# Graph attention with four edge slots per row in 440 tiles, in place of five slots in 362 tiles

## The edit

Rows have four slots and the loop body twelve tiles. The padded edges then fill 440 tiles. VectorE weights all four slots, in two pieces of two slots as before; ScalarE's second exponential and its eight weighting pieces are gone. VectorE's comparison that made the one-hot matrix is gone too; ScalarE makes it as relu(1 - (local - iota)^2), in two instructions, after the mark of absent slots in its step.

```diff
-        s.SL = 5
+        s.SL = 4
...
-        s.MB = 8
+        s.MB = 12
...
                     pool.wait_ge(weighted, 2 * (t - NB + 1))
-                    pool.sem_inc(turns, 1)
-                    pool.wait_ge(weighted_act, t - NB + 1)
...
-                slots = slice(0, EARLY) if first else slice(EARLY, ON_DVE)
+                slots = slice(0, EARLY) if first else slice(EARLY, SL)
...
-                nc.vector.tensor_scalar(onehot[:, u, :], K.iota_f[:], K.local[:, bass.ds(t, 1)], None, ALU.is_equal)\
-                    .then_inc(hot, 1)
...
-                if is_tile(*after(i, u, 2)):
-                    one_hot(*after(i, u, 2))
                 dve.wait_ge(reduced, t + 1)
...
                 nc.scalar.activation(e_ps[u % 2][:], shifted[:, b], ACT.Exp).then_inc(exps, 1)
-                nc.scalar.activation(e_act[:, b], shifted[:, b, ON_DVE:SL], ACT.Exp).then_inc(exps_act, 1)
...
-                for j in range(ON_DVE, SL):
-                    for h in range(H):
-                        last = nc.scalar.activation(ev[u % 2][:, j, h * S.HD:(h + 1) * S.HD],
-                                                    kv[b][:, j, D + h * S.HD:D + (h + 1) * S.HD], ACT.Copy,
-                                                    scale=e_act[:, b, j - ON_DVE, h:h + 1])
-                last.then_inc(weighted_act, 1)
+
+            def one_hot(i, u):
+                t = MB * i + u
+                if has(i, u, MB):
+                    act.wait_ge(summed, t - MB + 1)
+                if has(i, u, 1):
+                    act.wait_ge(hot, t)
+                nc.scalar.activation(square[:], K.iota_f[:], ACT.Square, bias=K.local[:, bass.ds(t, 1)], scale=-1.0)\
+                    .then_inc(squared, 1)
+                act.wait_ge(squared, t + 1)
+                nc.scalar.activation(onehot[:, u, :], square[:], ACT.Relu, bias=one[:], scale=-1.0).then_inc(hot, 1)
...
                     mark_absent(*after(i, u))
+                if is_tile(*after(i, u, 2)):
+                    one_hot(*after(i, u, 2))
                 act.wait_ge(dropped, t + 1)
```

More of the change, by code:

```diff
@@ L508, in build_attention @@
     GATHERS = 16 * SL
-    ON_DVE = SL - 1
     EARLY = 2
@@ L539, in build_attention @@
         shifted = sb("shifted", [P, NB, SL, H], F32)
-        e_act = sb("e_act", [P, NB, SL - ON_DVE, H], F32)
+        square = sb("square", [P, P], F32)
+        one = sb("one", [P, 1], F32)
         esum = sb("esum", [P, NB, H], F32)
@@ L573, in build_attention @@
         shifts = sem("shifts")
-        exps, exps_act = sem("exps"), sem("exps_act")
+        exps, squared = sem("exps"), sem("squared")
         esums = sem("esums")
         weighted = sem("weighted")
-        weighted_act = sem("weighted_act")
         hot = sem("hot")
@@ L685, in _ @@
             nc.vector.memset(pad_bias[:], -(S.V - 0.5) * S.FAR).then_inc(bias_ok, 1)
+            nc.vector.memset(one[:], 1.0).then_inc(bias_ok, 1)
             nc.vector.memset(upto[:, NB - 1, P - 1:P], S.EMPTY).then_inc(first_max, 1)
@@ L693, in shift @@
                 if has(i, u, NB):
-                    dve.wait_ge(exps_act, t - NB + 1)
+                    dve.wait_ge(exps, t - NB + 1)
                 nc.vector.tensor_tensor(shifted[:, b], score[:, b, 0:SL, :],
@@ L713, in sums @@
                     .then_inc(esums, 1)
[L715 to L718, removed]
-                nc.vector.tensor_scalar(onehot[:, u, :], K.iota_f[:], K.local[:, bass.ds(t, 1)], None, ALU.is_equal)\
-                    .then_inc(hot, 1)
-            one_hot(0, 0)
-            one_hot(0, 1)
             def step(i, u):
@@ L784, in attend @@
                     pe.wait_ge(weighted, 2 * t + 2)
-                    pe.wait_ge(weighted_act, t + 1)
                     if has(i, u, 2):
@@ L861, in exponentials @@
                 nc.scalar.activation(e_ps[u % 2][:], shifted[:, b], ACT.Exp).then_inc(exps, 1)
-                nc.scalar.activation(e_act[:, b], shifted[:, b, ON_DVE:SL], ACT.Exp).then_inc(exps_act, 1)
-                act.wait_ge(exps_act, t + 1)
-                if has(i, u, 2):
-                    act.wait_ge(summed, t - 1)
-                for j in range(ON_DVE, SL):
-                    for h in range(H):
-                        last = nc.scalar.activation(ev[u % 2][:, j, h * S.HD:(h + 1) * S.HD],
-                                                    kv[b][:, j, D + h * S.HD:D + (h + 1) * S.HD], ACT.Copy,
-                                                    scale=e_act[:, b, j - ON_DVE, h:h + 1])
-                last.then_inc(weighted_act, 1)
+            def one_hot(i, u):
[8 more added lines that the diff above has]
+                nc.scalar.activation(onehot[:, u, :], square[:], ACT.Relu, bias=one[:], scale=-1.0).then_inc(hot, 1)
             def copy_onehot(t):
@@ L906, in copy_fade @@
                 nc.scalar.activation(fadeT[:, b, :], fade_ps, ACT.Copy).then_inc(fadesT, 1)
-            act.wait_ge(bias_ok, 1)
+            act.wait_ge(bias_ok, 2)
             mark_absent(0, 0)
+            one_hot(0, 0)
+            one_hot(0, 1)
             copy_onehot(0)
```

## The program it belongs to

```python
q, k, v = jnp.split((nodes @ W_qkv).reshape(nV, 8, 96), 3, axis=-1)
scores = jnp.einsum('phi,phi->ph', q[src], k[dst]) / jnp.sqrt(jnp.float32(32))
m = jax.ops.segment_max(scores, src, num_segments=nV)
e = jnp.exp(scores - m[src])
denom = jax.ops.segment_sum(e, src, num_segments=nV)
w = e / denom[src]
wv = w[:, :, None] * v[dst]
att = jax.ops.segment_sum(wv, src, num_segments=nV).reshape(nV, 256)
```

## The kernel as it stood

| | us |
|---|---|
| median of three runs | 3950.26 |
| the profiled execution: time, span | 3943.9, 3942.1 |
| DVE (VectorE) busy | 3198.6 (81%) |
| PE (TensorE) busy | 2884.9 (73%) |
| ACT (ScalarE) busy | 2036.2 (52%) |
| POOL (GpSimd) busy | 1887.4 (48%) |
| from 1200 to 1600 us, in the attention stage: DVE, PE, POOL, ACT busy | 362.03, 305.44, 306.72, 271.53 of 400 |

### One profiled run, no edit

The page is one execution under the profiler, slowest core; times in us unless marked ns, Lnnn a source line. Parts: engine busy times, 40 slices in busy tenths (PEclk is TensorE's granted clock), DMA queues, the critical chain, the costliest instruction groups (busy, mean ns, idle before and its releaser), DMA issues. The chain is left out here.

```text
span 3942.1 us, 71458 instructions
## 1 busy us (share of the span) xinstructions
PE 2884.9 (73%) x15113; PEld 2243.4 (57%) x15113; DVE 3198.6 (81%) x6531; ACT 2036.2 (52%) x8383; POOL 1887.4 (48%) x1919
## 2 busy tenths in 40 slices
PE   1464347777777777777777777777758888988887
PEld 1453335655555555555555556565546676767676
DVE  9999968998999999999999999999955656565554
ACT  2232236666666666666666666666632222222222
POOL 1000057777777777777777777777720000000000
PEclk9766669899999989998899998989968899989899
DMA  3211156666666666666666666666640000000000
GB/s 104 92 62 50 43 165 196 193 196 196 194 195 194 196 196 196 195 196 195 196 196 196 196 196 193 194 196 196 198 109 15 23 19 20 21 18 21 18 21 11
DMA packets 315324, 523.29 MB, mean 133 GB/s; under 512 B 97969, under 2 KB 192290, under 8 KB 314934
## 3 DMA queue, kind: packets, MB, share of 16 engines
q0 software_dynamic: 144800, 409.84, 36.1%
q1 hardware_dynamic: 170262, 111.13, 9.8%
HBM read 551.96 MB, written 33.57 MB: 149 GB/s over the span
## 5 line engine op out<-in xcount | busy, mean ns | idle before, releaser
L660 POOL DMA_INDIRECT big<-kv_rows,att_idx x1810 | 1818.2, 1005 | 988.6 <-issue 517.6
L789 PE MATMUL att_sums_ps<-att_onehot,att_ev 128*128 128x128 f32 x7240 | 1104.0, 305 | 0.5
L789 PEld LDWEIGHTS att_sums_ps<-att_onehot,att_ev 128*128 128x128 f32 x7240 | 966.7, 211 | 41.9 <-issue 11.7
L868 ACT ACTIVATE att_ev<-big,att_e_act 128x32 f32<-128x32 f32 x2896 | 653.3, 308 | 34.9 <-PE att_sums_ps L792 20.2
L734 DVE TENSOR_TENSOR att_prod<-big,att_q_ps 128x1280 f32<-128x1280 f32 x362 | 534.3, 1476 | 57.3 <-DMA big<-kv_rows,att_idx 42.0
L740 DVE TENSOR_REDUCE att_raw<-att_prod 128x40 f32<-128x1280 f32 x362 | 537.7, 1485 | 0.0
L1141 POOL TENSOR_TENSOR mlp_rstd<-mlp_var,mlp_minus_half 125x2 f32<-125x2 f32 x75 | 51.9, 692 | 947.7 <-DVE mlp_var L1179 947.7
L704 DVE TENSOR_TENSOR att_ev<-big,att_e_ps 128x512 f32<-128x512 f32 x724 | 488.1, 674 | 12.4 <-issue 11.1
L837 PE MATMUL att_max_ps<-ident,att_rowmax 128*16 128x128 f32 x362 | 107.0, 296 | 388.2 <-DVE att_rowmax L753 388.1
L837 PEld LDWEIGHTS att_max_ps<-ident,att_rowmax 128*16 128x16 f32 x362 | 33.8, 93 | 518.4 <-issue 494.9
L810 PE MATMUL att_q_ps<-att_q,att_hotT 128*128 128x256 f32 x724 | 287.4, 483 | 1.0 <-ACT att_hotT L877 1.0
(11 more groups left out here) (197 smaller groups left out, 4765.6 us busy)
## 6 DMA issues: line engine op xcount, KB each, us to landing
att_q<-q_rows SPq DMA_DIRECT2D x362, 128.0 KB, 3.4
big<-kv_rows,att_idx POOLq DMA_INDIRECT x1810
kv_rows<-order_qkv SPq DMA_DIRECT2D x48, 256.0 KB, 2.0
mlp_h<-h_rows SPq DMA_DIRECT2D x25, 250.0 KB
mlp_xr<-in_x_dram SPq DMA_DIRECT2D x25, 250.0 KB
out_dram<-mlp_res SPq DMA_DIRECT2D x25, 250.0 KB
big<-in_x_dram SPq DMA_DIRECT2D x6, 1024.0 KB
q_rows<-order_qkv SPq DMA_DIRECT2D x48, 128.0 KB, 1.7
```

The costliest lines, as they stand in the source:

```text
L660: pool.indirect_dma_start(out=kv[b][:, j, :], out_offset=None, in_=K.kv_dram, in_offset=bass.IndirectOffsetOnAxis(ap=idx[:, u, j:j + 1], a ...
L789: nc.tensor.matmul(att_ps[u % 2][:, k, :], ev[u % 2][:, j, k * P:(k + 1) * P], onehot[:, u, :], start=j == 0, stop=j == SL - 1)
L868: last = nc.scalar.activation(ev[u % 2][:, j, h * S.HD:(h + 1) * S.HD], kv[b][:, j, D + h * S.HD:D + (h + 1) * S.HD], ACT.Copy, scale=e_ac ...
```

## Measured

The kernel now needs 6.3% more time.

The changed kernel takes 4196.76 us (median of 4 runs, 4190.95 to 4200.31) against 3949.15 us before on the same chips (4 runs, 3942.21 to 3953.42). The ratio is 1.0627, with a 95% interval of 1.0606 to 1.0649: it is slower by 248 us.

The account below looks back on a forecast made before the run. It took ScalarE's chain to bound each tile at 5.61 us: 440 tiles are 2468 us, plus 126 for turns, 2594 against 2375, about 220 us more. It predicted 4160 us, range 4050 to 4220.

Parts of the forecast that it names:

- GpSimd's floor: Attention stage, gathers on GpSimd: 1760 at 1.30 us take about 2290 us, 85 us less; 5.2 us per tile.
- VectorE's own saving: VectorE, each tile: product and reduction shrink by a fifth, 0.27 us each; weighting keeps two pieces of two slots.
- The comparison that left: VectorE's one-hot, each tile: removing it saves perhaps 0.06 us, as the score waits for the reduction.
- VectorE alone: Attention stage: VectorE's time per tile without waiting for other engines comes to about 5.35 us.
- ScalarE's chain: ScalarE, drop to exponentials: nothing of it is removed; only 0.33 us of slack can go, so 5.61 us per tile.
- 36 loop turns at an estimated 3.5 us add 126: Attention stage, where the loop body starts again: 36 turns at 3.5 us add 126 us to 2468 us.
- The sum of the stage: Attention stage after the change: 2468 us for 440 tiles plus 126 us for turns, 2594 us.
- The stage before: Attention stage before the change: five gathers give 6.56 us per tile, about 2375 us for 362 tiles.
- The way to the other side: Attention stage: drop-to-exponentials chain shortens, longer body hides turns, GpSimd's 5.2 us limits; kernel near 3870 us; faster 0.07.

## Review

### Why the prediction was right, and which of its terms were off

The forecast was 4160 us, with 4050 to 4220 us; the kernel takes 4196.8 us. Direction and range hold; the size of the loss was put at about 210 us and is 248 us. Three words are used below: the drop is VectorE's last step on the maxima of a tile, a quiet tile is the usual distance between two drops inside a loop body, and a turn is the tile in which the loop body starts again.

**The main cause.** The kernel has 440 tiles in place of 362, and a tile became shorter by only 0.58 us, from 6.55 to 5.97 us on average. With five slots put back alone, and everything else of the change kept, the kernel took 3937.8 us, 0.2% less than before. So the moves between engines did not by themselves cost the 248 us; the smaller, more numerous tiles did. To break even, a tile would have had to take 362/440 x 6.55 = 5.39 us, stalls included (the forecast asked for 5.2 us, which is GpSimd's new floor).

**GpSimd's floor, as said.** The forecast had GpSimd as the engine that set the time before, one gather in 1.31 us and five to a tile, and its floor fall to 5.2 us a tile. The changed kernel's gathers still take 1.30 us each, and GpSimd now waits 181 us in 1500 for VectorE to free buffers, where it waited 26 us. The limit that the change relaxes was real, but the next one stood close behind it: VectorE's quiet tile was 5.94 us before against GpSimd's 6.5 us.

**VectorE's own saving, as said.** The product fell from 1475 to 1202 ns and the reduction from 1485 to 1219 ns, with a fifth of their elements gone; the weighting, in two pieces of 674 ns, and the two scans of 0.47 and 0.41 us kept their length. The comparison that left was said to save about 0.06 us, since the score waits for the reduction anyway. From the start of the reduction to the start of the score it was 1.59 us before and is 1.25 us; 0.27 of the 0.34 us are the reduction's, so it saved 0.07 us. VectorE alone was put at about 5.35 us a tile; with the exponentials out of its way it took 5.30 us. The Trainium skill, page "VectorE: DVE Perf Modes", section "The TRN2 errata", gives (N + 151)/0.96 ns for an elementwise addition of two tensors of N elements in 32 bits. By that rule 1280 and 1024 elements take an estimated 1491 and 1224 ns, and the trace agrees within 2% for this multiplication (1475 and 1202 ns). From these two durations alone, an estimated 0.11 us of the instruction does not depend on the elements, and that is paid again in each of the 78 added tiles.

**ScalarE's chain, as said, and slightly too dear.** The forecast was that the chain from the drop to the exponentials keeps its length, because the eight weighting pieces that leave ScalarE stood behind the exponentials, and that it then ends last: 5.61 us a tile. The chain took 3.64 us before and 3.62 us after, VectorE's sum over slots now waits 0.17 us for it in a quiet tile, and such a tile takes 5.53 us. Of the 0.08 us, 0.05 us lie between the sum and the next drop, where the row maximum is 0.04 us shorter (321 to 284 ns); 0.02 us are the chain's, and 0.01 us is the sum's start behind the exponentials, which the forecast had put at 0.04 us and which is 0.03 us. Over 440 tiles this term was 35 us too large. With the same instructions and the exponentials moved ahead of three column updates on ScalarE, the kernel took 4082.5 us, 114 us less, with quiet tiles of 5.30 us. So about 114 of the 248 us were this chain, shown by that run, and the rest is what VectorE itself needs, and the turns.

**The step that was mis-sized: "36 loop turns at an estimated 3.5 us add 126".** The term was meant to hold everything between the quiet tile and the mean tile, and that is 2621.8 us of the stage less 439 distances of 5.53 us, 194 us. Two parts make it up. A turn costs 3.75 us (9.28 against 5.53), and there are 34, 128 us in all. The 126 us of the forecast come close to that by luck: it took 36 turns of 3.5 us. The other 405 tiles average 5.69 us, 0.16 us over the quiet one, another 65 us that the sum left out. The omission began in the forecast's reading of the kernel before: it put all of the 4.9 us that eight tiles lose at the turn, but the turn lost 3.6 us (9.56 against 5.94) and the other seven tiles 0.2 us each. The sum of the stage came to 2594 us and it takes 2622 us: 68 us too little here, 35 us too much in the quiet tile, and 5 us too much because 440 tiles have 439 distances. The stage before was put at 2375 us and took 2367 us.

Before, GpSimd's gathers set the mean and waits of this kind cost nothing as long as they stayed below it (with five slots and the moves kept, quiet tiles rose from 5.94 to 6.14 us and the mean stayed at 6.55 us); with no engine's steady rate above VectorE's chain they all count.

Two stretches of the changed kernel (us; busy time and count of TensorE's matmuls, its weight loads, VectorE, ScalarE and GpSimd; then granted clock of TensorE, share of the DMA engines, GB/s) show where such tiles lie:

```profile
1508.00:1520.00 12.00, 8.98 (x60) 6.46 (x58) 11.45 (x25) 7.28 (x33) 8.87 (x9) 1.00 0.69 194
1544.00:1556.00 12.00, 10.04 (x49) 7.79 (x50) 10.53 (x23) 6.60 (x29) 8.60 (x9) 0.76 0.67 192
```

In the first TensorE is granted its full clock (1.00, 2.4 GHz), and the drops lie 5.53 us apart. In the second it spends part of the time at 1.2 GHz. It holds two distances, 5.72 us at a granted clock of 1.00 still, and then 6.31 us at 0.56. The timeline of the latter has both places at which VectorE waits longer:

```profile
1550.63 1.78 PEld L774 LDWEIGHTS att_sums_ps<-att_onehot,att_ev 128*128 128x128 f32 x8
...
1553.23 0.19 DVE L710 TENSOR_REDUCE att_esum<-att_e_ps 128x8 f32<-128x32 f32 x1 [0.38 <-ACT att_e_ps L846]
...
1554.18 0.42 PE L822 MATMUL att_max_ps<-ident,att_rowmax 128*16 128x128 f32 x1
...
1554.74 0.47 DVE L749 TENSOR_TENSOR_SCAN att_upto<-att_flags,att_upto,att_max_ps 16x128 f32<-16x128 f32 x1 [0.52 <-PE att_max_ps L822]
```

Eight weight loads take 1.78 us there and 0.97 us at full clock; the transpose of the row maxima comes late, and the scan waits 0.52 us for it. ScalarE's chain holds a copy that needs a matmul of TensorE, so it lengthens with it. With the exponentials moved ahead, the chain had slack and the tiles outside the turns averaged 5.38 us at quiet tiles of 5.30 us, half of that excess. Between 1000 and 2440 us the changed kernel has 220 tiles outside the turns. The 146 at a granted clock of 0.99 or more average 5.56 us and the other 74 average 5.95 us, so nine tenths of the excess over 5.53 us lie in tiles at a lowered clock. That the clock is its cause is read from these figures and was not tested by a run of its own.

**The way to the other side did not open.** It needed ScalarE's chain to shorten by itself once ScalarE had less to do. ScalarE's busy time fell, but only its idle time ahead of the next drop grew: that wait is 1.20 us in the changed kernel and was 0.40 us.

**Twelve tiles to a body.** The longer body was part of the change. With 24 tiles to a body the kernel took 4145.6 us, 51 us less than with 12, so fewer turns help. And the one-hot's move to ScalarE, worth nothing in a quiet tile, pays at the turns: with the one-hot back on VectorE alone the kernel took 4280.2 us, 83 us more, with quiet tiles of 5.54 us and a mean turn of 10.95 us in place of 9.28 us.

### What to carry to other kernels

When rows or tiles are made smaller so that the engine that sets the rate gets less work in each, count how many more tiles there are, and ask of every other engine whether its tile shrinks by that ratio too; the work that does not depend on the size, and a chain across engines that keeps its length, become the limit. Work taken from an engine helps only where it stands ahead of the result that others wait for: here the eight instructions that left stood behind the exponentials, and the chain did not shorten, while putting the exponentials ahead of three other instructions was worth 114 us. A saving in the quiet tile is not the mean: take the distances of many tiles, and price what lies above the quiet one by itself.

### What the runs showed of the hardware

The start of a loop body again can cost an engine microseconds in which the profile shows no wait, and for VectorE that cost did not grow evenly with the body. In order of VectorE's operations in one body, waits not counted: 96 (before) stalled it 0.26 us at a turn, 132 (the changed kernel) 0.25 us, 144 (the one-hot back on VectorE) 3.38 and 1.91 us at one turn, 264 (24 tiles) 2.86 us. ScalarE stalled 2.4 to 3.7 us at the turns between 1000 and 2500 us, whichever of these bodies it ran. For the changed kernel:

```profile
1523.49 0.69 DVE L702 TENSOR_TENSOR att_ev<-big,att_e_ps 128x512 f32<-128x512 f32 x1 [0.25 <-issue]
...
1526.39 0.28 ACT L863 ACTIVATE att_hotT<-att_hot_ps 128x128 f32<-128x128 f32 x1 [2.83 <-issue]
...
1530.00 0.19 DVE L710 TENSOR_REDUCE att_esum<-att_e_ps 128x8 f32<-128x32 f32 x1 [3.14 <-ACT att_e_ps L846]
```

ScalarE's stall of 2.83 us comes back as VectorE's wait of 3.14 us for the exponentials. The Trainium skill, page "Runtime: NRT & Kernel Launch", section "Instruction fetch mechanics", says that a taken branch whose target is outside the window of code that the engine holds makes it fetch that code before it can go on. The rows fit: a stall at the turn only, and next to none on VectorE while its body is short. The profile also lists what the queue named "instruction" moved in a whole execution (packets, MB, share). It is shown here for the changed kernel, for the one-hot back on VectorE, and for 24 tiles:

```profile
q14 instruction: 203, 1.66, 0.1%
...
q14 instruction: 372, 3.05, 0.2%
...
q14 instruction: 366, 3.00, 0.3%
```

The first two have 34 turns each, so the kernel in which VectorE stalls moves 5 packets more at each turn; the third moves nearly as much with 16 turns. For which engine a packet was, the profile does not say, so that the stalls are code being fetched is likely and not shown.
